# A fusion network on one core: the last expert mixture in steps of one expert, and a scaling moved behind the score loop

### What does this kernel compute?

```python
h = h + L0_attn(layernorm(h))   # score products without softmax
h = h + L0_ffn(layernorm(h))    # causal attention with 4 heads, then a mixture of 8 SiLU experts
h = h + L1_attn(layernorm(h))   # additive attention: tanh(q + k), softmax
h = h + L1_ffn(layernorm(h))
...
# L1_ffn, the final mixture (8 experts, hidden size 128)
logits = mean(x, axis=1) @ Wr + br
routing_weights = softmax(logits)
expected_loads = routing_weights.sum(axis=0) * (N / B)
scale = where(expected_loads > capacity, capacity / expected_loads, 1.0)
routing_weights = softmax(routing_weights * scale)
top_w, top_i = top_k(routing_weights, 2)        # two experts for each image
top_w = softmax(top_w)
h = gelu(einsum('nd,edf->enf', xf, W1) + b1)
y = einsum('enf,efd->end', h, W2) + b2
out = einsum('ne,end->nd', w_dense, y)          # w_dense holds top_w at top_i
out = layer_norm(out + x, gamma, beta)
```

### What was edited?

The scaling of Z by its inverse deviation moves from behind the second image's row maxima to behind the eighth's. In the final mixture a pair of experts (`hidden` over two experts) becomes a `step` of one expert: the second group's product of one expert and the first group's product of the next. Gelus 0 to 7 and their products stand in front of the router as before, the context products of the last image stand ahead of the third step, one more step stands in front of the routing weights' first use, and 16 fillers (`keep_busy`) replace 12. The weights of the last two images are scaled on VectorE and no longer on GpSimd. Beta is added to H in two parts, the first of 12 tiles earlier. The input of the final mixture is centred while GpSimd takes the root, and then scaled for four tiles at a time. The diff leaves out the list of semaphores, from which `w2p` goes.

```diff
--- before
+++ after
@@ -40,6 +40,7 @@
 EARLY = 7
 POOLED = 6
 FT = (3, 4, 5, 6)
+EAGER = 8
 QK = (5, 0)
 XB = (0, 1, 3, 3)
 FILLS = 13
@@ -331,17 +332,20 @@
             for m in range(POOLED):
                 pool.wait_ge(S["u3"], m + 1)
                 nc.gpsimd.tensor_tensor(BW0[:, m, :], silu[:, m % 2, :], bw[:, m % 2, :], ALU.mult).then_inc(S["bw"], 1)
-            for name in ("z3", "z4"):
-                for g in range(PAIRS):
-                    inv_root(name, g, rstd)
+            for g in range(PAIRS):
+                inv_root("z3", g, rstd)
+            for g in range(PAIRS - 1):
+                inv_root("z4", g, rstd)
+            def with_beta(t, n):
+                nc.gpsimd.tensor_tensor(H[:, t, :], H[:, t, :], c("beta")[0:P].unsqueeze(1).to_broadcast([P, n, D]),
+                                        ALU.add).then_inc(S["hb"], 1)
+
+            pool.wait_ge(S["z5"], PAIRS - 1)
+            with_beta(slice(0, NT - 4), NT - 4)
+            inv_root("z4", PAIRS - 1, rstd)
             pool.wait_ge(S["z5"], PAIRS)
-            nc.gpsimd.tensor_tensor(H[:, :, :], H[:, :, :], c("beta")[0:P].unsqueeze(1).to_broadcast([P, NT, D]),
-                                    ALU.add).then_inc(S["hb"], 1)
-            pool.wait_ge(S["hb"], 1)
-            pool.wait_ge(S["wbc"], 1)
-            for b in range(B - 2, B):
-                nc.gpsimd.tensor_tensor(W2S[:, b, :, :], c("e2").rearrange("p (e d) -> p e d", e=NE),
-                                        bc(wBC[:, b, :], D), ALU.mult).then_inc(S["w2p"], 1)
+            with_beta(slice(NT - 4, NT), 4)
+            pool.wait_ge(S["hb"], 2)
 
             def last_sum(g):
                 t = slice(4 * g, 4 * g + 4)
@@ -518,14 +522,14 @@
             last_features(1)
             last_features(2)
 
-            def gelus(c0, experts):
-                for e in experts:
-                    n = c0 * NE + e
-                    act.wait_ge(S["e1_mm"], n // 2 + 1)
+            def gelus(numbers):
+                for n in numbers:
+                    c0, e = n // NE, n % NE
+                    act.wait_ge(S["e1_mm"], n + 1)
                     nc.scalar.activation(G1[:, 2 * c0:2 * c0 + 2, e, :], ps[:, 2 * (n % 3):2 * (n % 3) + 2, 0:CW], ACT.Gelu,
                                          bias=c("b1")[:, e:e + 1]).then_inc(S["gelu"], 1)
 
-            gelus(0, range(NE))
+            gelus(range(EAGER))
             last_features(PAIRS - 1)
             act.wait_ge(S["rl_max"], 1)
             nc.scalar.activation(rt[:, 1, :], rt[:, 0, :], ACT.Exp, accum_out=rs[:, 1:2]).then_inc(S["rl_exp"], 1)
@@ -542,9 +546,9 @@
                 nc.scalar.activation(oT[:, g % 2, :], bank(6 + g % 2, 128, N), ACT.Identity, bias=b2rows[:, g:g + 1]
                                      ).then_inc(S["oT"], 1)
 
-            gelus(1, range(6))
+            gelus(range(EAGER, 2 * NE - 2))
             token_rows(0)
-            gelus(1, range(6, NE))
+            gelus(range(2 * NE - 2, 2 * NE))
             for g in range(1, PAIRS):
                 token_rows(g)
 
@@ -716,9 +720,8 @@
                 bk = 4 - 4 * (b % 2)
                 V_.tensor_reduce(head_columns(b, 0), ps[0:P, bk:bk + NH, 0:P], axis=X, op=ALU.max)
                 V_.tensor_reduce(head_columns(b, 1), ps[0:P, bk:bk + NH, P:3 * P], axis=X, op=ALU.max).then_inc(S["nmax"], 1)
-                if b == 1:
-                    dve.wait_ge(S["rstd"], ROOT["z2"] + 1)
-                    V_.tensor_tensor(Z[:, :, :], Z[:, :, :], bc(rstd[:, :], D), ALU.mult).then_inc(S["z2"], 1)
+            dve.wait_ge(S["rstd"], ROOT["z2"] + 1)
+            V_.tensor_tensor(Z[:, :, :], Z[:, :, :], bc(rstd[:, :], D), ALU.mult).then_inc(S["z2"], 1)
 
 
             def mean_square(g):
@@ -976,15 +979,17 @@
                 seen(stats(H, g))
                 seen(moments(g))
                 variance(g)
+                t = slice(4 * g, 4 * g + 4)
+                n_centred[g] = marked(V_.tensor_tensor(Y[:, t, :], H[:, t, :], bc(mv[:, t, 0], D), ALU.subtract))
 
             def ffn_input(g):
 
                 dve.wait_ge(S["rstd"], ROOT["z4"] + g + 1)
-                for t in range(4 * g, 4 * g + 4):
-                    last = V_.tensor_scalar(XR[:, t, :, :], H[:, t, :].unsqueeze(1).to_broadcast([P, 2, D]), mv[:, t, 0:1],
-                                            rstd[:, t:t + 1], ALU.subtract, ALU.mult)
-                last.then_inc(S["z4"], 1)
-                standard(H, Z, rstd, g).then_inc(S["z5"], 1)
+                t = slice(4 * g, 4 * g + 4)
+                seen(n_centred[g])
+                V_.tensor_tensor(XR[:, t, :, :], Y[:, t, :].unsqueeze(2).to_broadcast([P, 4, 2, D]),
+                                 bc(rstd[:, t], D).unsqueeze(2).to_broadcast([P, 4, 2, D]), ALU.mult).then_inc(S["z4"], 1)
+                V_.tensor_tensor(Z[:, t, :], Y[:, t, :], bc(rstd[:, t], D), ALU.mult).then_inc(S["z5"], 1)
 
             for b in range(B):
                 shift_rows(b)
@@ -1070,7 +1075,7 @@
             seen(n_products)
             V_.tensor_reduce(b2rows[0:D, :], wb2[0:D, 0:B:2, :], axis=X, op=ALU.add)
             V_.tensor_reduce(b2rows[D:128, :], wb2[D:128, 1:B:2, :], axis=X, op=ALU.add).then_inc(S["b2"], 1)
-            for b in range(2, B - 2):
+            for b in range(2, B):
                 scale_weights(b)
             dve.wait_ge(S["z5"], PAIRS)
 
@@ -1091,7 +1096,7 @@
                     last = V_.scalar_tensor_tensor(Y[:, t, :], Y[:, t, :], mv[:, t, 0:1], c("gamma")[0:P],
                                                    ALU.subtract, ALU.mult)
                 last.then_inc(S["y_mean"], 1)
-            dve.wait_ge(S["hb"], 1)
+            dve.wait_ge(S["hb"], 2)
             dve.wait_ge(S["y_mean"], PAIRS)
             dve.wait_ge(S["rstd"], ROOT["y"] + PAIRS)
             for t in range(NT - 4, NT):
@@ -1518,8 +1523,6 @@
 
             for b in range(B):
                 image(b)
-            contract(B - 1, RND - 2)
-
             def last_transposes(g):
 
                 pe.wait_ge(S["z4"], g + 1)
@@ -1528,27 +1531,29 @@
                                                XR[:, 4 * g + t, :, :].rearrange("p a d -> p (a d)"), ident[0:P, 0:P])
                 last.then_inc(S["fT_mm"], 1)
 
-            def hidden(c0, e, pairs=range(2)):
-
-                n = c0 * NE + e
-                after(pe, "gelu", n - 1)
-                for i in pairs:
-                    g = 2 * c0 + i
-                    pe.wait_ge(S["fT"], g + 1)
-                    for k in range(2):
-                        last = mm(ps[:, 2 * ((n + k) % 3) + i, 0:CW], w("e1", e // 2 * FE, (e // 2 + 1) * FE)[64 * k:64 * k + 64],
-                                  TA[64 * k:64 * k + 64, g * CW:(g + 1) * CW])
-                if pairs[-1] == 1:
-                    last.then_inc(S["e1_mm"], 1)
+            def hidden(n, i):
+
+                e, g = n % NE, n // NE * 2 + i
+                if i == 0:
+                    after(pe, "gelu", n - 2)
+                pe.wait_ge(S["fT"], g + 1)
+                k = e % 2
+                made = mm(ps[:, 2 * (n % 3) + i, 0:CW], w("e1", e // 2 * FE, (e // 2 + 1) * FE)[64 * k:64 * k + 64],
+                          TA[64 * k:64 * k + 64, g * CW:(g + 1) * CW])
+                if i == 1:
+                    made.then_inc(S["e1_mm"], 1)
+
+            def step(n):
+
+                hidden(n - 1, 1)
+                if n < 2 * NE:
+                    hidden(n, 0)
 
             def mix(g, experts):
 
                 if experts[0] == 0:
                     after(pe, "fo", g - 1)
-                    if g < PAIRS - 1:
-                        pe.wait_ge(S["w2s"], 2 * g + 2)
-                    else:
-                        pe.wait_ge(S["w2p"], 2)
+                    pe.wait_ge(S["w2s"], 2 * g + 2)
                 pe.wait_ge(S["gelu"], g // 2 * NE + experts[-1] + 1)
                 for e in experts:
                     for i in range(2):
@@ -1565,30 +1570,36 @@
                                                oT[:, g % 2, t * P:(t + 1) * P], ident)
                 last.then_inc(S["o_mm"], 1)
 
+            contract(B - 1, RND - 2)
             last_transposes(0)
             last_transposes(1)
             values(B - 2)
             last_transposes(2)
-            hidden(0, 0, (0,))
+            hidden(0, 0)
+            step(1)
             keys_first(B - 1)
-            hidden(0, 0, (1,))
+            step(2)
             values(B - 1)
             pe.wait_ge(S["fT"], PAIRS - 1)
-            for e in range(2, NE, 2):
-                hidden(0, e)
+            for n in range(3, EAGER + 1):
+                step(n)
             last_transposes(PAIRS - 1)
             pe.wait_ge(S["msum"], 1)
             mm(bank(7, B, NE), ms[:, :], w("wr")).then_inc(S["rl_mm"], 1)
+            step(EAGER + 1)
             pe.wait_ge(S["wd"], 1)
             mm(bank(6, B, NE), ones[0:B, 0:B], rt[:, 2, :]).then_inc(S["ld_mm"], 1)
-            hidden(1, 0)
-            keep_busy(12, 7)
-            hidden(1, 2)
```

(12 more changed lines are left out.)

### Where does the old version spend its time?

One profiled execution on the slowest core, in us unless ns is written; L12 is line 12 of the kernel. 1 busy time (PEld: TensorE's weight loads), 2 busy tenths in 40 slices (PEclk: granted clock), 3 DMA queues, 4 the chain that ended last, 5 costly groups with the idle time before them and its releaser, 6 DMA issues.

```text
span 332.8 us, 6990 instructions
## 1 busy us (share of the span) xinstructions
PE 283.5 (85%) x2844; PEld 160.1 (48%) x2844; DVE 205.1 (62%) x644; ACT 151.6 (46%) x233; POOL 71.1 (21%) x83
## 2 busy tenths in 40 slices
PE   0579899898999889989898799889999999749891
PEld 0138655667866333334343245445555555424560
DVE  0069887724786766776877845483636446736666
ACT  1014110024534822333242278768988887675410
POOL 8637273003342700010000110000101001120245
PEclk9999999659999999999999969899999999998998
DMA  8999400000000000000100001100000000000001
GB/s 217 337 272 246 121 2 0 2 2 2 6 3 0 2 0 0 2 0 3 18 0 5 14 2 17 13 9 2 2 2 2 1 2 3 0 2 0 2 13 35
DMA packets 10435, 11.33 MB, mean 34 GB/s; under 512 B 8170, under 2 KB 8429, under 8 KB 10147
## 3 DMA queue, kind: packets, MB, share of 16 engines
q1 hardware_dynamic: 9168, 8.06, 10.1%
q10 hardware_dynamic: 803, 2.38, 2.0%
q0 software_dynamic: 432, 0.45, 0.8%
HBM read 10.65 MB, written 0.69 MB: 34 GB/s over the span
## 4 chain that ended last, share of the span: by engine, by line
PE 59%; DVE 18%; ACT 11%; issue 6%; DMA 3%; POOL 1%; ACTq 1%; POOLq 0%; DVEq 0%
PE ps L226 54%; ACT SP_ L500 6%; DMA xP<-in_patches_dram 3%; DVE up_sb L896 2%; DVE up_sb L901 2%; PE ps L1475 2%; DVE stat L576 1%; ACT LQ_ L525 1%; ACT SP_ L434 1%; ACT mT L494 1%; DVE yrec L745 1%; DVE mx L718 1%; PE ps L1242 1%; DVE mv L582 1%; DVE mT L939 1%
## 5 line engine op out<-in xcount | busy, mean ns | idle before, releaser
L500 ACT ACTIVATE SP_<-ps 128x1152 f32<-128x1152 f32 x64 | 68.7, 1129 | 14.4 <-PE ps L226 14.3
L300 POOL TENSOR_TENSOR rstd<-rstd,mhalf 96x4 f32<-96x4 f32 (+1 forms) x17 | 19.7, 1161 | 186.6 <-DVE rstd L587 186.4
L226 PE MATMUL ps<-TA,w 64*128 64x384 f32 (+1 forms) x240 | 53.7, 538 | 6.9 <-ACT LQ_ L525 2.6
L449 ACT ACTIVATE up_sb<-ps 128x384 f32<-128x384 f32 (+1 forms) x44 | 21.5, 491 | 49.0 <-PE ps L226 48.3
L226 PE MATMUL ps<-SP_,c 128*32 128x192 f32 x768 | 39.7, 342 | 2.7 <-DVE mT L939 2.0
L226 PE MATMUL ps<-RH,LQ_ 102*128 102x384 bf16 x192 | 40.1, 340 | 1.7 <-ACT SP_ L500 1.3
L226 PEld LDWEIGHTS ps<-SP_,c 128*32 128x32 f32 x768 | 23.3, 112 | 17.3 <-issue 11.3
L226 PEld LDWEIGHTS ps<-TA,w 64*128 64x128 f32 (+1 forms) x240 | 19.1, 186 | 25.1 <-issue 7.8
L226 PEld LDWEIGHTS ps<-RH,LQ_ 102*128 102x128 bf16 x192 | 17.0, 102 | 18.9 <-ACT SP_ L500 8.8
L226 PE MATMUL ps<-up_sb,c 128*64 128x192 f32 (+1 forms) x176 | 24.0, 352 | 2.1 <-DVE up_sb L901 2.0
L901 DVE TENSOR_TENSOR up_sb<-up_sb,ps 128x384 f32<-128x384 f32 (+1 forms) x33 | 18.3, 554 | 10.9 <-PE ps L226 5.6
(11 more groups left out here) (240 smaller groups left out, 460.5 us busy)
## 6 DMA issues: line engine op xcount, KB each, us to landing
LQ_<-in_rep_dram SPq DMA_DIRECT2D x8, 576.0 KB, 19.7
w<-in_w_dram ACTq DMA_DIRECT2D x1, 1345.5 KB, 11.7
c<-in_c_dram SPq DMA_DIRECT2D x1, 1181.0 KB, 16.2
xP<-in_patches_dram SPq DMA_DIRECT2D x3, 256.0 KB, 4.3
xP<-in_patches_dram ACTq DMA_DIRECT2D x3, 256.0 KB, 7.4
out_dram<-Y SPq DMA_DIRECT2D x8, 48.0 KB, 1.6
sel<-in_sel_dram POOLq DMA_DIRECT2D x1, 352.0 KB, 7.4
qrows<-qp SPq DMA_DIRECT2D x8, 36.0 KB, 1.9
```

The source lines that it names most:

```text
L226: return nc.tensor.matmul(out_, lhsT, rhs, start=start, stop=stop, **k)
L300: nc.gpsimd.tensor_tensor(part, part, mhalf[:, 0:tiles], ALU.pow).then_inc(S["rstd"], 1)
L449: nc.scalar.activation(silu[0:rows, m % 2, :], ps[0:rows, 3 * (m % 2), 0:CW], ACT.Silu).then_inc(S["silu"], 1)
L500: nc.scalar.activation(TH[:, r % 4, :, :], ps[:, 3 * (r % 2):3 * (r % 2) + 3, 0:CW], ACT.Tanh).then_inc(S["tanh"], 1)
```

### How long did it take before?

| what | value |
|---|---|
| median of 2 runs | 332.53 us (330.17 and 334.9) |
| the profiled execution: time, span | 334.52 us, 332.8 us |
| TensorE matmul, weight load: busy share | 85%, 48% |
| VectorE, ScalarE, GpSimd: busy share | 62%, 46%, 21% |
| mean granted TensorE clock | 0.955 |
| chain that ended last: TensorE, VectorE, ScalarE | 59%, 18%, 11% |

### What was expected?

The prediction took the score path to alternate between score products and VectorE's row maxima, TensorE-bound after the clock falls; 5.5 us there plus 4.5 us in the final mixture, 10 us off 332.5, gave 322.5 us, range 318.5 to 327.5.

### Faster or slower?

Run time went down by 2.2%.

The kernel after takes 324.73 us (median of 11 runs, 323.62 to 327.1), the kernel before beside it 334.56 us (median of 10, 330.09 to 336.09). The ratio is 0.9783, 95% interval 0.9731 to 0.9834. All ratios here leave out runs over 1.5% above the shortest of the same kernel, and with them most of the runs of before with the lowest mean clocks, so they lie nearer to one than the ratios of the medians. A second measurement gave 325.92 against 332.35 us, ratio 0.9819 (0.9753 to 0.9885).

What follows compares the result with a forecast made beforehand.

Steps and rivals of the forecast that it cites:

- The clock in the score stage: Causal scores: Z's scaling costs a 1.2 us gap, then five images TensorE-bound at half clock; moving it saves some 5.5 us.
- The first eight Gelus in steps of one expert: Final mixture: single-expert steps keep three buffers turning, so the first eight Gelus end about 2.8 us earlier, the router following.
- The wait of the routing weights: Final mixture: a pair runs ahead of the routing-weight product; about 1 us gained, perhaps 0.5 us lost to longer low-clock fillers.
- way to no gain: Clock falls in score stage without the gap too, and sixteen low-clock fillers take back the final stage's gain; about 331 us.
- The weights of the last images on VectorE: Final mixture: removing GpSimd's two products frees VectorE, worth about 1.7 us with the bias product.
- Three steps between the first two mixes: Final mixture: three steps now standing between the first two mixes cost about 0.5 us.
- The tail: End of the kernel: output sums, statistics and stores stay unchanged.

### Why was the prediction right, and which term was wrong?

The main cause is the causal-score stage: with the scaling of Z out of the loop TensorE has no gap of 1.2 us, and its clock does not fall behind it. In the profiled pair this stage fell from 19.77 to 13.91 us, 5.86 of 7.5 us; the final mixture gave 2.69 us. With Z put back alone, the kernel after took 330.08 us and not 324.73 or 325.92 (medians). The mean clocks of all timed runs agree: of 25 runs of the kernel before on one chip, eleven have 0.956 or less and took 333.0 to 337.1 us, the others 329.1 to 332.6; of 20 runs of two other kernels with the gap 13 have 0.957 or less; of 39 runs of kernels in which Z is moved or the gap filled none is below 0.964. In a run of before whose clock holds in that stage, the stage is worth 0.95 us, and the final mixture is the larger gain.

- **The clock in the score stage.** The prediction said that the gap costs 1.2 us and then makes TensorE the bound at half clock, 5.5 us in all. With the gap open, the stage took 18.2 to 19.8 us in five of six profiled executions and 14.86 us in one, where the clock held. Without the gap (Z moved, or eight fillers in it) the clock held in all five profiled executions: 13.9 us, or 14.86 us with VectorE's time still paid. So the mechanism is right: the gap's own price was 0.95 us (forecast 1.2), and the low clock's 3.3 to 4.9 us where it fell (forecast 4.3). The prediction took one profile for every run. With only Z moved the kernel took 329.17 us against 332.25 us (medians; ratio 0.9964): its stage gained 5.86 us in the profile, and the two stages behind it, up to the last Tanh, lost 1.5 us to where else the clock fell.
- **The first eight Gelus in steps of one expert.** Forecast 2.8 us. From the last Tanh's end to the router's product 17.29 us became 14.55 us: 2.74 us, of which 0.93 us is an earlier first Gelu and 1.81 us less time between the Gelus. Right by the two timelines; no run has this step alone.
- **The wait of the routing weights.** Forecast 1 us gained, with perhaps 0.5 us lost to longer fillers. This step failed. The weights waited 1.11 us before and 2.29 us after: in place of 0.5 us gained, 1.2 us lost. The sixteen fillers, most of them at half clock, took 5.88 us. With eight fillers the clock was low for as long, 6.8 us, but the wait was 0.49 us and the final stage 47.57 us, not 49.29: 4.41 us shorter than before, about what was forecast. With Z put back in the loop the clock returned in time, the sixteen took 3.66 us, and the stage 47.34 us. So the prediction's way to no gain came true in part: sixteen fillers at the low clock took back some of the final stage's gain, not all of it.
- **The weights of the last images on VectorE.** Forecast 1.7 us. From the copy of the routing weights to the first mix 3.46 us became 1.74 us: 1.72 us. With this alone in the kernel before, the second product fell from 1.54 to 0.69 us, so GpSimd's products beside it were the cause. The Trainium skill's page "SBUF — State Buffer", section "Who interferes with whom", says that a VectorE instruction with two SBUF inputs contends with a GpSimd instruction that reads SBUF; the traces agree, with 1.54 us beside GpSimd's product and 0.69 us without it.
- **Three steps between the first two mixes.** Forecast 0.5 us lost. From the first mix to the first transposes 6.99 us became 7.63 us: 0.64 us.
- **The tail.** Forecast unchanged: 15.12 us before, 15.06 us after.

The terms of the final mixture as measured: 2.74 - 1.18 + 1.72 - 0.64 = 2.64 us, where 4.5 were forecast. The total of 324.73 us lies in the range, 2.2 us above the 322.5 forecast. That the medians differ by 9.8 us where 10 were forecast is partly luck: in the second measurement, 332.35 against 325.92 us, they differ by 6.4. Six of the ten runs of before took 334 us or more in the first, three of thirteen in the second.

What stays open is the rest of the difference between usual runs. In a run of before whose clock holds in the score stage, 0.95 and 2.7 us are accounted for, 3.6 us; the ratio of 0.9783 means about 7.2 us. Part of that is runs of before in which the clock fell. Another part is where else it falls: the stages from the first Exp to the last Tanh's end took between 204.0 and 208.1 us in the eleven profiles. The work that the change moves there (the centring, part of beta) is not the reason: with Z put back, where the clock fell at the same places as in the first profile of before, these stages took 206.5 us against 206.4. How large each part is, no run separates.

### What carries over to other kernels?

In a loop where TensorE waits for VectorE at each turn, one long VectorE operation costs more than its own time if TensorE's clock falls behind the gap; put work that nobody waits for behind the loop, or fill the gap. Fillers meant to hold the clock up are priced at the low clock when they stand in front of something that is waited for: here sixteen took 5.9 us, and with eight, at 3.6 us, the clock was back before the first mix as well. Move work from GpSimd to VectorE when VectorE's own operations beside it are on the path and stretched by it, as here from 0.69 to 1.54 us.

### What did the runs show of the hardware?

The clock fell behind one TensorE gap of 1.2 us, in five of six profiled executions of the same score loop; in the sixth it held: 18.2 to 19.8 us and 14.86 us for the same stage. The Trainium skill's page "TensorE: Matmul & The Clock Gate", section "What's actually happening", notes that one kernel shows different numbers of products at the low clock from run to run, at its start; the traces show such a spread in the middle of a kernel, with the numbers above.

Where the clock falls also moves between stages that a change does not touch: with Z moved alone it was low near 165 us, where the first profile of before shows none, and that stage took 3.7 us more and the next one 2.2 us less; the unedited kernel before did the same once, near 150 us. A gain read from one stage of one profile is therefore not yet a gain of the kernel.
